# Every TensorE product of a recurrent kernel issued as four products on 32 columns of the array

### Which function is being tuned?

```python
def step(h, xs):
    xzt, xrt, xht = xs
    z = jax.nn.sigmoid(xzt + h @ U_z + vz)
    r = jax.nn.sigmoid(xrt + h @ U_r + vr)
    hh = jnp.tanh(xht + r * h @ U + vh)
    h_new = (1.0 - z) * h + z * hh
    return (h_new, h_new)
_, out_t = jax.lax.scan(step, h0, xs)
...
x = x + causal_mean(out)            # then, per token:
x = x + ffn(cond2(x, cond))         # cond2: top-2 of 8 experts + shared; ffn: attention + top-2 of 4 experts
```

### What was edited?

`mm` issues each product as four, each with 32 of the 128 columns of the weights and into 32 of the output's partitions, with the same moving operand. Transposes, a special operation before, are such products with the identity. Fillers and the warming products keep their number of moving columns, with 32 columns of weights. The tables of places and fillers are new (their numbers are cut here).

```diff
             def mm(o, w, r, start=True, stop=True):
-                return pe.matmul(o, w, r, start=start, stop=stop, skip_group_check=True)
+
+                n = w.shape[1] // 4
+                for k in range(4):
+                    last = pe.matmul(o[32 * k:32 * k + 32], w[:, n * k:n * k + n], r, start=start, stop=stop,
+                                     skip_group_check=True)
+                return last
 
             def transpose(o, x):
-                return pe.transpose(o, x, ident)
+                return mm(o, x, ident)
+
+            def stream(o, n, start=False):
+                pe.matmul(o, idle[:, 0:P // 4], idle[:, 0:n], start=start, stop=True, skip_group_check=True)
 
             def filler(bk, n):
                 while n > 0:
-                    mm(bk[:, P:P + min(n, 3 * P)], idle[:, 0:P], idle[:, 0:min(n, 3 * P)], start=False)
+                    stream(bk[0:P // 4, P:P + min(n, 3 * P)], min(n, 3 * P))
                     n -= 3 * P
...
             def warm(n):
                 for _ in range(n):
-                    mm(b1[:, 0:3 * P], idle[:, 0:P], idle[:, :])
+                    stream(b1[0:P // 4, 0:3 * P], 3 * P, start=True)
...
-FILL_LATE = 226
+FILL_LATE = 239
```

More of the change, by code:

```diff
@@ L31 @@
     "act.exps": (
[8 rows of a table removed]
[8 rows of a table added]
     ),
     "act.mixture": (
[L42 to L49, removed]
+        (184, 189, 191, 195, 201, 208,),
+        (258, 261, 263, 265, 269, 272,),
+        (337.01, 339, 341, 342, 345, 348,),
@@ L50 @@
+        (404, 406, 407, 408, 413, 417,),
+        (468, 470, 473, 474, 477, 480,),
+        (533, 534, 535, 536, 537, 538,),
+        (580, 603, 606, 609, 616, 617,),
+        (619, 620, 621, 622, 623, 624,),
     ),
     "act.part1": (
[8 rows of a table removed]
[8 rows of a table added]
     ),
     "act.qkv": (
[L62 to L66, removed]
@@ L67 @@
-        (432, 446, 446.01, 447, 447.01, 448,),
-        (499, 508, 509, 511, 512, 513,),
-        (551, 562, 563, 564, 565, 566,),
+        (108, 121, 121.01, 122, 123, 123.01,),
+        (185, 202, 204, 205, 205.01, 207,),
+        (254, 273, 273.01, 274, 275, 275.01,),
+        (317.01, 334, 335, 335.01, 337, 338,),
+        (378, 391.01, 392, 395, 395.01, 396,),
+        (448, 465, 465.01, 466, 467, 467.01,),
+        (514, 525, 526, 527, 528, 531,),
+        (555, 570, 571, 572, 573, 576,),
@@ L70 @@
     ),
     "act.spreads": (
[8 rows of a table removed]
[8 rows of a table added]
     ),
     "dve.attention": (
[8 rows of a table removed]
[8 rows of a table added]
     ),
     "dve.gate": (
[8 rows of a table removed]
[8 rows of a table added]
     ),
     "dve.mixture": (
[L102 to L109, removed]
+        (197, 198, 199, 213, 214, 216, 218,),
@@ L110 @@
+        (265, 266, 267, 275, 276, 277, 278,),
+        (343, 344, 345, 350, 351, 352, 355,),
+        (409, 410, 411, 419, 420, 421, 422,),
+        (475, 476, 478, 482, 483, 484, 485,),
+        (552, 553, 554, 567, 569, 570, 572,),
+        (615, 616, 617, 625, 626, 627, 628,),
+        (638, 640, 641, 647, 648, 649, 650,),
     ),
     "dve.part1": (
[8 rows of a table removed]
[8 rows of a table added]
     ),
     "dve.prefix": (
[L122 to L129, removed]
+        (64, 65, 66, 67,),
+        (128, 131, 132, 133,),
+        (193, 194, 195, 196,),
+        (257, 258, 259, 260,),
+        (320, 321, 322, 322.01,),
+        (383, 384, 385, 385.01,),
+        (447, 448, 450.01, 451.01,),
+        (511, 513, 516,),
     ),
     "dve.qkv": (
-        (105, 106, 112,),
-        (177, 178, 184,),
-        (233, 234, 240,),
@@ L135 @@
[L135 to L139, removed]
+        (109, 110, 118,),
+        (185, 186, 192,),
+        (255, 256, 262,),
+        (318, 319, 329,),
+        (379, 380, 387,),
+        (449, 450, 460,),
+        (514, 515, 526,),
+        (578, 579, 583,),
     ),
     "dve.router": (
[8 rows of a table removed]
[8 rows of a table added]
     ),
     "dve.setup": (
-        (0, 2, 4, 6, 7, 8, 8.01, 9, 10, 11, 12, 13, 14, 15, 16,),
+        (0, 2, 4, 6, 7, 8, 8.01, 9, 12, 13, 14, 15, 16, 17, 18,),
@@ L153 @@
     ),
     "pe.mixture": (
[13 rows of a table removed]
[13 rows of a table added]
     ),
     "pe.part1": (
[16 rows of a table removed]
[16 rows of a table added]
     ),
     "pe.qkv": (
[L188 to L191, removed]
-        (376,),
-        (446.01,),
-        (509,),
-        (638,),
+        (121,),
+        (201,),
+        (270,),
+        (334,),
+        (392,),
+        (465,),
+        (540,),
+        (637,),
     ),
     "pe.scores": (
[12 rows of a table removed]
[12 rows of a table added]
     ),
     "pe.values": (
[18 rows of a table removed]
[18 rows of a table added]
     ),
@@ L233 @@
         (19, 20, 21, 22,),
-        (29, 30, 31, 32,),
+        (31, 32, 33, 34,),
         (42, 43, 44, 45,),
         (53, 54, 55, 56,),
-        (65, 66, 67, 68,),
+        (66, 67, 68, 69,),
         (77, 78, 79, 80,),
@@ L242 @@
         (2, 3, 4, 6,),
-        (13, 14, 15, 16,),
-        (24, 25, 26, 28,),
+        (13, 14, 15, 17,),
+        (25, 26, 27, 29,),
         (36, 37, 38, 39,),
-        (48, 49, 50, 51,),
-        (60, 61, 62, 63,),
-        (72, 73, 75, 76,),
-        (84, 85, 87, 88,),
+        (48, 49, 50, 52,),
+        (60, 61, 62, 64,),
+        (72, 73, 74, 75,),
+        (84, 85, 86, 88,),
     ),
@@ L252 @@
         (12, 18,),
-        (33, 34,),
+        (24, 30,),
         (41, 46,),
         (57, 58,),
-        (69, 70,),
+        (65, 70,),
         (81, 82,),
@@ L272 @@
         (5,),
-        (17,),
-        (27,),
+        (16,),
+        (28,),
         (40,),
-        (52,),
-        (64,),
-        (74,),
-        (86,),
-    ),
-}
-FILL_AFTER = (0, 768, 0, 0, 0, 0, 0, 0, 0, 0, 0, 0, 0, 0, 0, 0, 0, 0, 0, 0, 0, 0, 0, 0, 928, 0, 0, 0, 0, 928, 0, 0, 0,
+        (51,),
+        (63,),
+        (76,),
+        (87,),
+    ),
+}
+FILL_AFTER = (0, 0, 0, 800, 0, 0, 0, 0, 256, 0, 0, 0, 0, 0, 0, 0, 0, 768, 0, 0, 0, 0, 0, 256, 0, 0, 0, 0, 384, 0, 0,
[4 rows of a table added]
               0, 0, 0, 0, 0, 0, 0, 0, 0, 0, 0, 0, 0, 0, 0, 0, 0, 0, 0, 0, 0, 0, 0, 0, 0, 0, 0, 0, 0, 0, 0, 0, 0, 0, 0,
               0, 0, 0, 0, 0, 0, 0, 0, 0, 0, 0, 0, 0, 0, 0, 0, 0, 0, 0, 0, 0, 0, 0, 0, 0, 0, 0, 0, 0, 0, 0, 0, 0, 0, 0,
[5 rows of a table removed]
-FILL_LATE = 226
[1 row of a table added]
+FILL_LATE = 239
 FILL = {1: 0, 2: 1024, 3: 992, 4: 1024, 5: 992, 6: 1024, 7: 992, 8: 1024, 9: 1024, 10: 1024, 11: 1024, 12: 1024,
```

### Where does the old version spend its time?

One profiled execution on the slowest core, in us unless ns is written; L12 is line 12 of the kernel. 1 busy time (PEld: TensorE's weight loads), 2 busy tenths in 40 slices (PEclk: granted clock), 3 DMA queues, 4 the chain that ended last, 5 costly groups with the idle time before them and its releaser, 6 DMA issues.

```text
span 565.2 us, 12850 instructions
## 1 busy us (share of the span) xinstructions
PE 555.5 (98%) x4645; PEld 497.8 (88%) x4645; DVE 306.8 (54%) x1709; ACT 256.9 (45%) x1159; POOL 88.3 (16%) x107
## 2 busy tenths in 40 slices
PE   9999999999999999999999999999999999999996
PEld 7777888788899898998989989999999999898885
DVE  3433555455656565565556655565555665662533
ACT  2233333335444453446444454355444556464551
POOL 3000001500051005100150005100231005106101
PEclk9999999999999999999999999999999999999998
DMA  8000000000000000000000000000000000000000
GB/s 344 11 2 1 2 1 2 2 1 2 1 2 1 6 2 2 0 2 6 2 2 1 7 1 2 1 2 6 1 2 1 2 6 2 1 6 1 1 2 9
DMA packets 2079, 6.32 MB, mean 11 GB/s; under 512 B 224, under 2 KB 1376, under 8 KB 1760
## 3 DMA queue, kind: packets, MB, share of 16 engines
q1 hardware_dynamic: 2016, 5.51, 2.6%
HBM read 4.99 MB, written 0.52 MB: 10 GB/s over the span
## 4 chain that ended last, share of the span: by engine, by line
PE 95%; DMA 2%; DVE 1%; ACT 1%; issue 0%; SPq 0%; POOL 0%; DVEq 0%
PE b L543 35%; PE bk_r L543 27%; PE bk_h L543 18%; PE bk_z L543 11%; PE b L546 4%; DMA ffn_sb<-ffn 2%; ACT p_t L944 0%; POOL rs L1373 0%; DVE ao_m L1223 0%; ACT xn_f L955 0%; DVE nmax L1203 0%; DVE base L1317 0%; ACT gf L959 0%; ACT ge L886 0%; DVE xn L1237 0%
## 5 line engine op out<-in xcount | busy, mean ns | idle before, releaser
L856 ACT ACTIVATE tr<-bk_r 128x4 f32<-128x4 f32 x256 | 44.4, 173 | 145.4 <-PE bk_r L543 144.3
L997 DVE SCALAR_TENSOR_TENSOR g_in<-tr,hist 128x4 f32<-128x4 f32 x256 | 43.2, 169 | 96.8 <-ACT tr L856 94.8
L543 PE MATMUL bk_z<-hist,u_half 128*128 128x4 f32 x510 | 92.9, 253 | 0.0
L543 PE MATMUL bk_r<-kept,u_half 128*128 128x4 f32 x510 | 92.4, 252 | 0.0
L861 ACT ACTIVATE th<-bk_h 128x4 f32<-128x4 f32 x256 | 44.4, 174 | 103.9 <-PE bk_h L543 102.7
L543 PE MATMUL bk_h<-idle 128*128 128x384 bf16 (+6 forms) x460 | 91.4, 302 | 0.0
L543 PEld LDWEIGHTS bk_r<-new,u_half 128*128 128x128 f32 x510 | 77.8, 190 | 14.9 <-DVE new L1004 1.3
L543 PEld LDWEIGHTS bk_h<-g_in,u_half 128*128 128x128 f32 x512 | 77.4, 190 | 15.2 <-DVE g_in L997 1.5
L1004 DVE SCALAR_TENSOR_TENSOR new<-tz,th 128x4 f32<-128x4 f32 x256 | 42.1, 164 | 83.0 <-ACT th L861 80.3
L543 PE MATMUL bk_h<-g_in,u_half 128*128 128x4 f32 x512 | 79.8, 226 | 0.0
L543 PE MATMUL bk_r<-new,u_half 128*128 128x4 f32 x510 | 78.6, 225 | 0.7 <-DVE new L1004 0.7
(11 more groups left out here) (208 smaller groups left out, 879.8 us busy)
## 6 DMA issues: line engine op xcount, KB each, us to landing
ffn_sb<-ffn SPq DMA_DIRECT2D x1, 1986.0 KB, 13.3
mix_sb<-mix SPq DMA_DIRECT2D x1, 1416.0 KB, 9.0
x_sb<-xT SPq DMA_DIRECT2D x1, 512.0 KB, 6.0
out<-fin SPq DMA_DIRECT2D x8, 64.0 KB, 1.5
rec_sb<-rec SPq DMA_DIRECT2D x1, 448.0 KB, 3.6
first_sb<-first SPq DMA_DIRECT2D x1, 272.5 KB, 2.9
cst_sb<-cst SPq DMA_DIRECT2D x1, 234.0 KB, 6.1
```

The source lines that it names most:

```text
L543: return pe.matmul(o, w, r, start=start, stop=stop, skip_group_check=True)
L856: act.activation(tr[:, t % 2, :], at(bk_r, t), ACT.Tanh, scale=0.5).then_inc(R["r_act"], 1)
L997: dve.scalar_tensor_tensor(g_in[:, t % 2, :], tr[:, t % 2, :], 1.0, h_of(t - 1), ALU.add, ALU.mult).then_inc(R["g_ready"], 1)
```

### How long did it take before?

| what | value |
|---|---|
| median of 3 runs | 568.5 us (565.25 to 568.58) |
| the profiled execution's own time, and its span | 567.0 us, 565.2 us |
| PE busy, passes | 555.5 us (98%), 4645 |
| PEld busy, loads | 497.8 us (88%), 4645 |
| DVE, ACT, POOL busy | 306.8, 256.9, 88.3 us |
| chain of waits that ended last | PE 95%, DMA 2%, DVE 1%, ACT 1% |
| fillers on bk_h and bk_r | 460 and 369 passes, 91.4 and 75.5 us |
| mean granted clock of TensorE | 0.997 of full speed |

### Did it help?

The edit saved 6.7% of the run time.

The changed kernel takes 529.7 us (median of 4 runs, 527.98 to 530.72) against 567.8 us before (median of four runs; 568.5 was that of the first three): ratio 0.933, interval 0.929 to 0.938. The forecast was 525 us, the range 475 to 585.

What follows compares the result with a forecast made beforehand. TensorE was taken as the bound, through each early step's dependent path and later through being full, mostly with weight loads; 568.5 us less 2 x 0.09 x 256 = 46 gives about 522, a few us back make 525; range 475 to 585 us.

Steps and rivals of the forecast that it cites:

- the two 0.42 us stretches of each step: Early step, first weight load to tanh, for the products on new and g_in: estimated 0.09 us off each.
- the bounds of none and 0.16 us: Saving per small product: none if loads stayed serial, 0.16 us if a quarter of its 0.21 us were left.
- all 256 steps, 46 us: Two small products on each step's path, 0.09 us off each, over 256 steps: 46 us, to about 522 us.
- the other two small products: Each step's small products not on its path: shortening them only frees TensorE for the tiles' products; no saving of their own counted.
- the sum: 568.5 us less 2 x 0.09 x 256 = 46 us gives about 522; a few us back make 525.
- the circle's share: Each step's path through the products on new and g_in: its 2 x 0.09 us saving counted in all 256 steps.
- A few us back: Tiles' products, 128 moving columns, gain little and transposes take two passes: a few us lost, 522 to 525 us.
- The strongest way to the other side: TensorE: issuing, not loading, sets the pitch; 360 us more, about 930 us; slower by over 1% given 0.26.
- the smaller risk: TensorE's clock, granted at 1.00: fillers on a quarter of the array may no longer hold it; no size or own chance.

### Why was the prediction right?

Measured: 567.8 us to 529.7. The main cause is that a product of a 128x128 weight with 4 columns, issued as four products on 32 columns each, has its loads and passes side by side: from its first load to the tanh that reads it 0.32 and 0.31 us instead of 0.42, and 0.06 us of TensorE instead of 0.22 where the next one is ready. With the tables of places and fillers of the kernel before, the quartered products, transposes and fillers alone brought 538.3 us; the new places brought the last 8.6 us.

- The prediction took the two 0.42 us stretches of each step and estimated 0.09 us off each. It was 0.10 and 0.11, and the early step went from 1.70 to 1.47 us. The mechanism was right; the size was chosen between the bounds of none and 0.16 us, with no row behind it, so that it fits is in part luck. The Trainium skill says the same of the mechanism, in "TensorEngine Tiling (Array Packing)", section Tiling Modes: tiles run independently, and different ones can load and multiply in parallel. The trace agrees: eight loads of 32 columns, 0.108 us each on average, are over in 0.16 us together, where two of 128 columns took 0.30.
- It multiplied by all 256 steps, 46 us, and put the other two small products at next to nothing. The 256 steps did end 45.7 us earlier, but that agreement is luck: the sum has no term for the new tables. With the old tables the steps ended only 28.1 us earlier (454.8 against 482.9 us), 5.5 of it in the first 32 steps and 22.6 in the 224 loaded ones; the new tables added the other 17.6. What the sum had too large is the circle's share in the loaded steps. A tanh more on the circle, 0.07 us a step (538.4 us in all), lengthened the 224 loaded steps by only about 60% of itself; and 0.12 us more of fillers in 242 half steps, which leave the circle alone (542.2 us), came through by about 40%. So the circle does not set the pace of these steps alone, and room on TensorE counts as well. How much each gave is not shown: 60% of 0.23 us a step would be 31 us over the loaded steps, more than the 22.6 that they gained with the old tables, a total that has the pauses told of next in it. The shares hold for small changes around the new kernel, and no run shows that they add up over the whole change.
- Its sum missed a cost. TensorE issues 16,774 passes instead of 4,645 and stands still for 20.2 us in 38 pauses that the trace puts down to issue, 0.53 us each on average. The trace points to the supply of instructions. The instruction queue brings 131 packets of 16,384 bytes, one for every 256 of TensorE's loads and passes. All 37 pauses of 0.15 us and more between 100 and 435 us lie a whole number of such blocks apart (to within 9 instructions), and each ends 1.2 to 1.6 us after a packet landed, whether the packet took 0.9 or 1.6 us. The packets came 3.7 us apart there (median); with only the steps' products in quarters they came 5.8 us apart, and there was no pause.
- "A few us back" for the tiles' products and transposes: the stretch behind the last step grew from 82.3 to 91.2 us. With quartered products at the old places it was 84.5 us (539.3 - 454.8). So about 2.2 us lie with the quartered products, as said, though that is within the 2.7 us by which runs of one kernel differ, and the other 6.7 with the new places, which leave more work for the end and gain more in the steps.
- The strongest way to the other side was a pitch of 0.05 us for each load and pass, 0.40 us for a quartered product, 930 us in all. It did not come: eight pairs in 0.06 us. Issue is felt only as the pauses.
- The clock was the smaller risk: 0.997 granted before and after, at the 2.4 GHz level, with fillers on 32 columns of weights.

That every product was changed, not only the four of a step, is part of the gain. With only the steps' products and the fillers in quarters, the pauses vanished and yet the kernel took 550.2 us; with the two products on the circle, or the two off it, whole among quarters it took 605.8 and 588.8 us, more than before any change. In these two, a product behind a whole one started 0.31 us after it instead of 0.21; in the one with only the steps' products in quarters, two whole products of a tile held TensorE for 0.65 us, where four such passes took 0.47 us of the chain before the change. The Trainium skill states this in "TensorEngine Tiling (Array Packing)", section Tiling Modes, Key Properties: changing the tiling mode, not just the tile, drains TensorE. The traces agree, at about 0.10 us a change.

What stays open: how the gain divides between the shorter circle and the room on TensorE; what the fillers on 32 columns give by themselves, since they leave three strips free and no run changes them alone; and what the pauses cost in the end. No run changes the supply of instructions by itself, so that the pauses are waits for it rests on their place in the trace.

### What carries over to other kernels?

A chain of small dependent float32 products with few moving columns can be held up by its weight loads, as here; cutting each into four column strips shortened it. It paid most with the whole instruction stream, fillers and transposes too, in the same cut: 529.7 us, against 550.2 with only the steps' products and fillers cut. To learn whether a kernel's steps hang on a chain or on an engine's load, add a small known dose to each alone and see what share comes through; taking back half of such a change can mislead, since the mixture has a price of its own. When a change comes with a new schedule, run it with the old one too: here the products gave 28.9 of the 37.5 us, and the schedule the rest. Count the instructions: a fourfold stream brought its own pauses.

### What did the runs show of the hardware?

- A change between whole and 32-column products cost about 0.10 us each time (0.31 us instead of 0.21 to the next loads). Two of the three mixtures were slower than the kernel with all products whole, and all three slower than the one with all in quarters.
- The four strips run apart from each other: behind the pause from 331.58 to 332.03 us two passes of the product on new started at 332.05, and the last two of the earlier product on k_c at 332.20.
- TensorE's pauses for issue stood whole blocks of 256 loads and passes apart, and ended 1.2 to 1.6 us after a 16,384-byte packet of the instruction queue had landed.
- Two tanh of 128x4 on ScalarE, the second waiting for nothing, start 0.07 us apart though each is shown with 0.17 us.
